# Batch 0's attention ahead of batch 1's, and layer 1's keys and values in the first stage, of a two-layer attention and expert block

### What does this kernel compute?

```python
x = x + _L0_xcond_ref(_layernorm(x), ctx, ctx, tau, delta, ...)   # x: (16, 128, 128)
x = x + _L0_ffn_ref(_layernorm(x), ...)
x = x + _L1_xcond_ref(_layernorm(x), ctx, ctx, tau, delta, ...)
x = x + _L1_ffn_ref(_layernorm(x), ...)

def _L0_xcond_ref(q, k, v, tau, delta, Wq, bq, Wk, bk, Wv, bv, Wo, bo):   # 16 heads of 8
    scores = jnp.einsum('blhe,bshe->bhls', qh, kh)
    scores = scores * tau[:, None, None, :] + delta[:, None, None, :]
    a = jax.nn.softmax(scale * scores, axis=-1)
    out = jnp.einsum('bhls,bshd->blhd', a, vh).reshape(B, L, D)
    return out @ Wo.T + bo

def moe_forward(x, Wg, bg, W1, b1, W2, b2):   # 8 experts, 512 wide, top 2
    gates = jax.nn.softmax(x @ Wg + bg, axis=-1)
    ...
    h = jax.nn.gelu(jnp.einsum('btd,edh->bteh', x, W1) + b1[None, None], approximate=False)
    eo = jnp.einsum('bteh,ehd->bted', h, W2) + b2[None, None]
    return jnp.einsum('bte,bted->btd', g, eo)
```

### What was edited?

In the list of TensorE's pieces, layer 0's attention of batch 0 now stands ahead of batch 1's, with value:1 and key1 between its late steps, and most of batch 1's attention after PV stands between H and Y pieces of batch 0. The list has 41 fillers in place of 87: 35 in place of 66 before layer 1, and 6 in place of 21 in layer 1's attention of batch 1. key1 and value:1 use batch 0's banks. The lists of VectorE and ScalarE follow the new order, with the copy of shift on ScalarE. x of batch 0 comes in a transfer of its own. The gates and b2 are padded with zeros to 128 rows, which GpSimd writes first, and b2's transfer moves to SyncE's queue, ahead of the experts' weights, behind a wait for those zeros.

```diff
 ORDER = """
-fill:15,7,0 shift:0 key0:0,0 key0:0,1 key0:1,0 xT1:0,0 key0:1,1 fill:1,1,1 q:0,0,0 q:0,0,1 xT1:0,1 rows:0 fill:5,3,2 A:0,0
-q:0,1,0 q:0,1,1 value:0 fill:12,3,3 mT:0,0,0 mT:0,0,1 fill:3,7,4 A:0,1 B:0,0,0 B:0,0,1 fill:8,0,5 PV:0,0,0 fill:2,2,6 PV:0,0,1
-mT:0,1,0 pT:0,0,0 PV:0,0,2 mT:0,1,1 PV:0,0,3 pT:0,0,1 pT:0,0,2 fill:3,6,7 pT:0,0,3 B:0,1,0 B:0,1,1 oT:0,0 fill:6,4,8 wo:0,0
-PV:0,1,0 PV:0,1,1 fill:2,5,9 pT:0,1,0 PV:0,1,2 pT:0,1,1 PV:0,1,3 fill:1,5,10 pT:0,1,2 fill:2,5,11 pT:0,1,3 fill:2,3,12 xT2:0,0
-fill:4,3,13 oT:0,1 lg:0,0 H:0,0,0,0 wo:0,1 H:0,0,0,1 key1:0 H:0,0,1,0 Y:0,0,0,0 H:0,0,1,1 Y:0,0,0,1 xT2:0,1 H:0,0,2,0 Y:0,0,1,0
...
-Y:0,0,7,1 key1:1 key1:2 key1:3 value:1 H:0,1,0,0 H:0,1,0,1 xT1:1,0 H:0,1,1,0 q:1,0,0 q:1,0,1 H:0,1,1,1 H:0,1,2,0 Y:0,1,0,0 A:1,0
...
-H:1,0,2,1 Y:1,0,0,1 A:1,1 H:1,0,3,0 H:1,0,3,1 Y:1,0,1,0 Y:1,0,1,1 H:1,0,4,0 Y:1,0,2,0 mT:1,1,0 mT:1,1,1 Y:1,0,2,1 Y:1,0,3,0
-B:1,1,0 B:1,1,1 fill:8,6,14 PV:1,1,0 fill:2,6,15 PV:1,1,1 pT:1,1,0 PV:1,1,2 pT:1,1,1 PV:1,1,3 pT:1,1,2 fill:10,2,16 pT:1,1,3
-fill:1,3,17 H:1,0,4,1 Y:1,0,3,1 oT:1,1 H:1,0,5,0 Y:1,0,4,0 wo:1,1 H:1,0,5,1 gT:1,0 H:1,0,6,0 Y:1,0,4,1 Y:1,0,5,0 H:1,0,6,1
...
+fill:15,7,0 shift:0 key0:0,0 xT1:0,0 key0:0,1 q:0,0,0 q:0,0,1 key0:1,0 xT1:0,1 A:0,0 key0:1,1 q:0,1,1 value:0 rows:0 fill:4,0,1
+mT:0,0,0 mT:0,0,1 q:0,1,0 fill:3,2,2 B:0,0,0 B:0,0,1 A:0,1 PV:0,0,0 PV:0,0,1 PV:0,0,2 pT:0,0,0 pT:0,0,1 PV:0,0,3 fill:2,5,3
+pT:0,0,2 pT:0,0,3 value:1 fill:2,2,4 mT:0,1,0 mT:0,1,1 oT:0,0 key1:0 fill:2,7,5 wo:0,0 key1:1 key1:2 key1:3 B:0,1,0 B:0,1,1
+xT2:0,0 fill:7,4,6 lg:0,0 H:0,0,0,0 PV:0,1,0 PV:0,1,1 H:0,0,0,1 PV:0,1,2 PV:0,1,3 pT:0,1,0 pT:0,1,1 H:0,0,1,0 pT:0,1,2 pT:0,1,3
+H:0,0,1,1 Y:0,0,0,0 oT:0,1 H:0,0,2,0 Y:0,0,0,1 wo:0,1 H:0,0,2,1 Y:0,0,1,0 H:0,0,3,0 Y:0,0,1,1 H:0,0,3,1 Y:0,0,2,0 xT2:0,1
+H:0,0,4,0 Y:0,0,2,1 lg:0,1 H:0,0,4,1 Y:0,0,3,0 H:0,0,5,0 Y:0,0,3,1 H:0,0,5,1 Y:0,0,4,0 H:0,0,6,0 Y:0,0,4,1 gT:0,0 H:0,0,6,1
+H:0,1,0,0 gb:0,0 H:0,0,7,0 Y:0,0,5,0 H:0,0,7,1 Y:0,0,5,1 Y:0,0,6,0 Y:0,0,6,1 Y:0,0,7,0 Y:0,0,7,1 H:0,1,0,1 H:0,1,1,0 Y:0,1,0,0
+H:0,1,1,1 Y:0,1,0,1 xT1:1,0 H:0,1,2,0 Y:0,1,1,0 q:1,0,0 q:1,0,1 H:0,1,2,1 H:0,1,3,0 Y:0,1,1,1 A:1,0 H:0,1,3,1 H:0,1,4,0
...
+H:1,0,4,0 Y:1,0,2,1 mT:1,1,0 mT:1,1,1 H:1,0,4,1 H:1,0,5,0 B:1,1,0 B:1,1,1 Y:1,0,3,0 Y:1,0,3,1 Y:1,0,4,0 PV:1,1,0 PV:1,1,1 gT:1,0
+pT:1,1,0 PV:1,1,2 PV:1,1,3 pT:1,1,1 pT:1,1,2 fill:5,2,7 pT:1,1,3 fill:1,3,8 H:1,0,5,1 Y:1,0,4,1 oT:1,1 H:1,0,6,0 Y:1,0,5,0
...
     if kind == "key1":
-        return {0: (0,), 2: (1,)}.get(at[0], ())
+        return {0: (4,), 2: (5,)}.get(at[0], ())
     if kind == "value":
-        return (3,) if at[0] else (0,)
+        return (7,) if at[0] else (0,)
...
-        b2_sb = sb("b2_sb", [EXPERTS, LAYERS, P])
+        b2_sb = sb("b2_sb", [P, LAYERS, P])
...
-        logits, shifted, expd, numer, rank, gates, weight = (
-            sb(n, [P, NB, EXPERTS]) for n in ("logits", "shifted", "expd", "numer", "rank", "gates", "weight"))
+        logits, shifted, expd, numer, rank, weight = (
+            sb(n, [P, NB, EXPERTS]) for n in ("logits", "shifted", "expd", "numer", "rank", "weight"))
+        gates = sb("gates", [P, NB, P])
...
-        gates_t = sb("gates_t", [EXPERTS, NB, P])
+        gates_t = sb("gates_t", [P, NB, P])
...
-            sp.dma_start(early_sb[:, :], early).then_inc(in_early, 16)
+            sp.dma_start(early_sb[:, 0:P], early[:, 0:P]).then_inc(in_first, 16)
+            sp.dma_start(early_sb[:, P:N_EARLY], early[:, P:N_EARLY]).then_inc(in_early, 16)
             sp.dma_start(ident_sb[:, :], ident_q).then_inc(in_ident, 16)
             sp.dma_start(attn_w_sb[:, :], attn_w).then_inc(in_attn_w, 16)
             sp.dma_start(late_sb[:, :], late).then_inc(in_late, 16)
+            sp.wait_ge(gate_zeros, 2)
+            sp.dma_start(b2_sb[0:EXPERTS, :, :], b2.rearrange("e (a d) -> e a d", a=LAYERS)).then_inc(in_b2, 16)
...
+            pool.memset(b2_sb[:, :, :], 0.0).then_inc(gate_zeros, 1)
+            pool.memset(gates[:, :, :], 0.0).then_inc(gate_zeros, 1)
...
-                    pe.matmul(bank[j // 2][:, (j % 2) * T:(j % 2 + 1) * T], spread_unit(1, "k", j), ctx_t, start=True, stop=True)\
+                    pe.matmul(bank[4 + j // 2][:, (j % 2) * T:(j % 2 + 1) * T], spread_unit(1, "k", j), ctx_t, start=True, stop=True)\
...
-                    pe.transpose(bank_of(piece)[0:EXPERTS, 0:P], gates[:, b, :], ident).then_inc(attn_full, 1)
+                    pe.transpose(bank_of(piece)[:, 0:P], gates[:, b, :], ident).then_inc(attn_full, 1)
...
-            act.dma_start(b2_sb[:, :, :], b2.rearrange("e (a d) -> e a d", a=LAYERS)).then_inc(in_b2, 16)
...
+
+            def shift_rows():
+                act.wait_ge(*full(("shift", 0)))
+                act.activation(shift_tile[:, :], bank_of(("shift", 0))[:, 0:T], ACT.Copy).then_inc(reading(("shift", 0)), 1)
...
-            spread(0, "k"); spread(0, "q"); turned(0, 0); spread(1, "k"); spread(1, "q"); queries(0, 0); turned(0, 1)
-            rows_everywhere(); queries(0, 1); values(0); exponential(0, 0, 0); exponential(0, 0, 1); exponential(0, 0, 2)
-            exponential(0, 0, 3); heads(0, 0, 3); exponential(0, 1, 0); exponential(0, 1, 1); exponential(0, 1, 2)
...
+            spread(0, "k"); spread(0, "q"); shift_rows(); turned(0, 0); queries(0, 0); spread(1, "k"); spread(1, "q"); turned(0, 1)
+            values(0); rows_everywhere(); queries(0, 1); exponential(0, 0, 0); exponential(0, 0, 1); exponential(0, 0, 2)
+            exponential(0, 0, 3); heads(0, 0, 3); values(1); exponential(0, 1, 0); stream(0, 0); exponential(0, 1, 1)
+            exponential(0, 1, 2); exponential(0, 1, 3); router_exponential(0); hidden_units(0, 0, 0, 0); hidden_units(0, 0, 0, 1)
...
-            def shift_rows():
-                dve.wait_ge(*full(("shift", 0)))
-                dve.tensor_copy(shift_tile[:, :], bank_of(("shift", 0))[:, 0:T]).then_inc(reading(("shift", 0)), 1)
...
+                                               in0=bank[4 + j // 2][:, (j % 2) * T:(j % 2 + 1) * T].rearrange("p (b t) -> p b t", b=NB),
                                                scalar=early_sb[:, at:at + 1], in1=shift_tile[:, :].rearrange("p (b t) -> p b t", b=NB),
...
+                if (layer, k, b) == (0, 0, 1):
+                    dve.wait_ge(in_early, 16)
...
-                    dve.tensor_scalar(gates[:, b, :], numer[:, b, :], rpicked, None, ALU.mult).then_inc(gates_ready[b], 1)
+                    if layer == 0:
+                        dve.wait_ge(gate_zeros, 2)
+                    dve.tensor_scalar(gates[:, b, 0:EXPERTS], numer[:, b, :], rpicked, None, ALU.mult).then_inc(gates_ready[b], 1)
...
-                dve.tensor_copy(gates_t[:, b, :], bank_of(piece)[0:EXPERTS, 0:P]).then_inc(reading(piece), 1)
+                dve.tensor_copy(gates_t[:, b, :], bank_of(piece)[:, 0:P]).then_inc(reading(piece), 1)
...
-            statistics(0, 0, 0); statistics(0, 0, 1); aggregate(0, 0, 0); aggregate(0, 0, 1); guard_variance(0, 0, 0)
-            guard_variance(0, 0, 1); query_biases(); shift_rows(); keys(0, 0); normalise(0, 0, 0); keys(0, 1); keys(0, 2)
-            normalise(0, 0, 1); keys(0, 3); keys(1, 0); keys(1, 2); keys(1, 1); keys(1, 3); queries(0, 0); add_attention_bias(0, 0)
-            add_attention_bias(0, 1); maximum(0, 0, 0); maximum(0, 0, 1); maximum(0, 0, 2); maximum(0, 0, 3); queries(0, 1)
-            queries_with_maxima(0, 0, 0); queries_with_maxima(0, 0, 1); maximum(0, 1, 0); maximum(0, 1, 1); maximum(0, 1, 2)
-            maximum(0, 1, 3); heads(0, 0, 0); heads(0, 0, 1); queries_with_maxima(0, 1, 0); heads(0, 0, 2)
...
-            late_keys(2); late_keys(3); normalise(1, 0, 0); add_attention_bias(1, 0); queries(1, 0); maximum(1, 0, 0)
-            maximum(1, 0, 1); maximum(1, 0, 2); maximum(1, 0, 3); weigh(0, 1, 0); weigh(0, 1, 1); queries_with_maxima(1, 0, 0)
...
+            statistics(0, 0, 0); aggregate(0, 0, 0); guard_variance(0, 0, 0); statistics(0, 0, 1); aggregate(0, 0, 1)
+            guard_variance(0, 0, 1); query_biases(); normalise(0, 0, 0); normalise(0, 0, 1); keys(0, 0); keys(0, 1); keys(0, 2)
+            keys(0, 3); queries(0, 0); keys(1, 0); keys(1, 1); maximum(0, 0, 0); maximum(0, 0, 1); maximum(0, 0, 2)
+            maximum(0, 0, 3); queries(0, 1); keys(1, 2); queries_with_maxima(0, 0, 0); queries_with_maxima(0, 0, 1); keys(1, 3)
+            add_attention_bias(0, 0); add_attention_bias(0, 1); maximum(0, 1, 0); heads(0, 0, 0); heads(0, 0, 1); maximum(0, 1, 1)
+            heads(0, 0, 2); maximum(0, 1, 2); maximum(0, 1, 3); denominators(0, 0); softmax_end(0, 0); queries_with_maxima(0, 1, 0)
+            turned_heads(0, 0); queries_with_maxima(0, 1, 1); add_to_stream("wo", 0, 0); statistics(0, 1, 0); aggregate(0, 1, 0)
+            guard_variance(0, 1, 0); late_keys(0); late_keys(1); normalise(0, 1, 0); late_keys(2); late_keys(3); router(0, 0, 0)
```

(96 more changed lines are left out.)

24 lines of the change are left out of this document (15 added, 9 removed).

### Where does the old version spend its time?

How to read it: one execution, slowest core, us unless ns; L and a number is a source line. 1 busy time by engine, 2 the same in 40 slices (tenths; PEclk the granted TensorE clock), 3 DMA queues, 4 the chain that set the end, 5 groups by cost and what they waited for, 6 DMA issues and landing times.

```text
span 115.0 us, 2955 instructions; the slowest of 8 cores (112.7 to 115.0 us)
## 1 busy us (share of the span) xinstructions
PE 110.4 (96%) x1123; PEld 96.4 (84%) x1123; DVE 59.6 (52%) x213; ACT 61.1 (53%) x180; POOL 10.7 (9%) x19
## 2 busy tenths in 40 slices
...
GB/s 28 275 186 315 335 329 306 329 346 314 336 170 1 3 0 6 0 0 0 0 6 0 0 0 6 3 0 6 0 0 0 6 0 3 23 6 0 0 0 23
DMA packets 3345, 9.66 MB, mean 84 GB/s; under 512 B 378, under 2 KB 1154, under 8 KB 3332
## 3 DMA queue, kind: packets, MB, share of 16 engines
...
HBM read 9.34 MB, written 0.13 MB: 82 GB/s over the span
## 4 chain that ended last, share of the span: by engine, by line
PE 91%; DVE 4%; POOL 1%; issue 1%; ACT 1%; DVEq 0%
PE bank L426 25%; PE bank L433 24%; PE bank L313 11%; PE bank L389 5%; PE bank L365 4%; PE bank L354 4%; PE bank L380 4%; PE bank L327 3%; PE bank L395 3%; PE bank L373 2%; POOL expd L287 1%; PE bank L418 1%; DVE k_tile L587 1%; PE bank L348 1%; PE bank L317 1%
## 5 line engine op out<-in xcount | busy, mean ns | idle before, releaser
L515 ACT ACTIVATE hidden<-bank,late_sb 128x128 f32<-128x128 f32 x128 | 39.3, 365 | 24.3 <-PE bank L426 24.1
L426 PE MATMUL bank<-xt,w_sb 128*128 128x128 f32 x256 | 39.3, 281 | 0.7 <-ACT hidden L515 0.5
L433 PE MATMUL bank<-w_sb,hidden 128*128 128x128 f32 x256 | 36.0, 276 | 0.0
L426 PEld LDWEIGHTS bank<-xt,w_sb 128*128 128x128 f32 x256 | 33.2, 192 | 2.5 <-ACT hidden L515 0.9
L433 PEld LDWEIGHTS bank<-w_sb,hidden 128*128 128x128 f32 x256 | 32.2, 192 | 0.2
L750 DVE SCALAR_TENSOR_TENSOR early_sb<-bank,gates,early_sb 128x128 f32<-128x128 f32 x32 | 11.2, 351 | 20.3 <-PE bank L433 20.0
L313 PE MATMUL bank<-warm 128*128 128x256 bf16 x87 | 14.1, 300 | 1.1 <-DVE warm L761 1.1
L491 ACT ACTIVATE probs<-bank 128x512 f32<-128x512 f32 x16 | 8.3, 602 | 7.9 <-PE bank L380 7.9
L638 DVE TENSOR_REDUCE max_cols<-bank 128x4 f32<-128x512 f32 x16 | 9.9, 686 | 4.3 <-PE bank L365 4.3
L313 PEld LDWEIGHTS bank<-warm 128*128 128x128 bf16 x87 | 8.9, 108 | 3.8 <-DVE warm L761 1.1
L283 POOL TENSOR_TENSOR rstd<-var_eps,minus_half 128x1 f32<-128x1 f32 x8 | 4.4, 549 | 80.1 <-DVE var_eps L605 80.1
...
## 6 DMA issues: line engine op xcount, KB each, us to landing
...
shifts_sb<-shifts ACTq DMA_DIRECT2D x1, 5.1 KB
```

The costliest lines, as they stand in the source:

```text
L426: last = pe.matmul(bank_of(piece)[:, columns(n)], w_sb[:, layer, e, columns(2 * half + n)], xt2[:, b, :], start=True, stop=True)
L433: last = pe.matmul(y_of(layer, b, e), hidden_of(layer, b, e)[:, c, :], w_sb[:, layer, e, FF + c * P:FF + (c + 1) * P], start=c == 0, stop= ...
L515: ins = act.activation(hidden_of(layer, b, e)[:, c, :], bank_of(piece)[:, columns(n)], (ACT.Relu, ACT.Gelu)[layer], bias=late_sb[:, C_B1 + ...
```

### How long did it take before?

| | before |
|---|---|
| time, median of 3 runs (lowest to highest) | 117.35 us (117.27 to 118.34) |
| profiled execution, its own time | 116.77 us |
| its span on the slowest core (all cores) | 115.0 us (112.7 to 115.0) |
| TensorE busy, weight loads beside it | 110.4 us (96%), 96.4 us (84%) |
| VectorE, ScalarE, GpSimd busy | 59.6 us, 61.1 us, 10.7 us |
| chain that ended last | PE 91%, DVE 4%, POOL 1%, ACT 1% |
| granted TensorE clock | 1.0 on every core |
| read from HBM | 9.34 MB |

### Faster or slower?

The kernel now needs 6.4% less time.

The kernel after the change takes 109.86 us (median of 4 runs, 109.54 to 110.38) against 117.31 us before (4 runs, 116.76 to 118.34): the ratio is 0.936, with a 95% interval of 0.9284 to 0.9435. That is 7.45 us less. The profiled execution's span falls from 115.0 to 107.9 us on its slowest core, 7.1 us less. The ratios leave out runs in which one die was slowed by a lower granted clock; the medians keep them.

What follows compares the result with a forecast made beforehand. The prediction took TensorE to bound the kernel, with 91% of the chain that ended last. From 117.35 us it took 5.0 us of fillers and added 1.5 us of new waits: 113.85, say 113.9 us, range 112.3 to 116.8.

Steps and rivals of the forecast that it cites:

- Only columns no longer streamed shorten TensorE: Whole kernel: time falls only by columns TensorE no longer streams, less any new idle time; what goes is 46 fillers.
- the zero-padded gate products add no columns to stream: Gate products on TensorE: padding them with zeros adds no columns to stream; no time was given for it.
- Products and weights stay the same: TensorE's work: the change leaves products and weights as they were, so only fillers go; no time was given for it.
- 46 x 0.109 is 5.0 us: Fillers, 31 in the first stage and 15 in layer 1's attention of batch 1: removing them takes off 5.0 us.
- 1.5 us of new waits appear: First stage, where VectorE also has layer 1's key copies: new waits add 1.5 us back to the time.
- start about 4 us earlier: End of the first stage: layer 0's first experts were estimated to start about 4 us earlier than before.
- The other side: Strongest opposing case: TensorE idles 5.0 us where fillers were and 1.2 us more, 118.6 us; slower by over 1%, chance 0.06.
- added copies and its fixed order hold batch 0 up: VectorE in the opposing case: its copies and order delay batch 0, with 1.2 us of idling behind late softmax steps.
- x lands sooner: Start of the first stage: batch 0's input x arrives earlier than before; no separate time was given for it.

### Why was the prediction wrong?

The kernel fell from 117.31 to 109.86 us. The main cause is the new order of the two batches, which let 46 products of zeros (fillers) go with little waiting in their place: with two other gains undone, that is with the gate products over 8 rows and the attention's narrow products in 15 groups as before, the kernel took 112.52 us beside 117.00 us for the kernel before, 4.48 us less. With 46 fillers taken out and the old order kept, only 0.5 to 1.2 us were gained. The two other gains were worth 2.94 us. The forecast was 113.9 us with a range down to 112.3, which is the time before less all of the fillers: nothing else was allowed to gain. So the direction and this mechanism were right, and a second one was missing.

- **Only columns no longer streamed shorten TensorE, and "the zero-padded gate products add no columns to stream".** This step failed. Columns were not the whole cost. A product over 8 rows between products over 128 took 0.41 us instead of 0.24 us and made its neighbours 0.09 and 0.10 us longer. With 8-row gate products put back in the kernel after, the stretch from layer 0's first expert product to TensorE's last product was 80.00 us instead of 78.58, 1.42 us more; full-height gates alone in the kernel before brought 1.4 us by the medians and 1.1 us in this stretch.
- **"Products and weights stay the same", so the order of the products was given no price.** This failed in the same way. The products of probabilities and values use the array as 128 rows by 32 columns. The new order puts them side by side, in 8 groups instead of 15. With 15 groups again the same stretch, which then holds 11 of them and not 6, took 80.10 us instead of 78.58, 1.52 us more, or 0.30 us a group. Both undone together cost 2.94 us, so the forecast missed 2.9 us here.
- **A filler costs 0.109 us, and "46 x 0.109 is 5.0 us".** This price held. The fillers were padding for waits that the old order had: with 46 taken from the kernel before and its order kept, it took 117.91 us beside 118.47 (1.2 us less on cores at full clock), and TensorE idled 0.61 us for VectorE's maxima where seven of them had been.
- **"1.5 us of new waits appear".** The term was too large. 5.0 us of fillers less 4.48 us measured leaves 0.5 us that came back, net of whatever the earlier x and the other transfers gave; the rows of the first stage show 0.47 and 0.29 us of new idle time. VectorE, feared as too busy, was busy 3.34 us of the 5 from 15 to 20 us, where it had been 4.07: batch 0's maxima now end at 14.25 us and not at 15.84, ahead of that window, and batch 1's stand between copies of batch 0's heads. With the 2.9 us above, this 1.0 us is 3.9 of the 4.0 us between 113.9 and 109.86.
- **Layer 0's first experts "start about 4 us earlier".** They start 2.72 us earlier on the slowest core (26.93 after 29.65 us), and layer 1's keys and values now stand ahead of them. Only 1.14 us of this lie behind the first scores (17.54 against 16.40 us from these to the first expert product). The other 1.58 us lie ahead of them, where six fillers, four instructions of batch 1's keys and the spreading of the rows no longer stand; the prediction did not name this part. It also varies from core to core: the first scores began at 9.78 to 12.11 us before and at 9.22 to 10.83 us after.
- **The other side: VectorE's "added copies and its fixed order hold batch 0 up", and the time is 118.6 us.** No such wait is there. The longest row in which TensorE waits for VectorE behind the start is 0.47 us, for the queries of batch 0.
- **Batch 0's "x lands sooner".** It does: its statistics begin at 3.46 us instead of 4.25. This transfer of its own was not tried apart, and its share of the 4.48 us stays open.

The Trainium skill, in "TensorEngine Tiling (Array Packing)", section Key Properties, says that changing the tiling mode drains TensorE. The rows agree for the 128 by 32 products: four expert instructions take 0.45 us elsewhere and 0.64 us between two groups of them. That a drain is what costs the time there is not shown by any run.
